# Order of the issue lists, masks ahead of the scores, and two stack transfers on ScalarE's queue

**Profiler page.** One profiled execution on the slowest core, in us unless ns is written; L12 is line 12 of the kernel. 1 busy time (PEld: TensorE's weight loads), 2 busy tenths in 40 slices (PEclk: granted clock), 3 DMA queues, 4 the chain that ended last, 5 costly groups with the idle time before them and its releaser, 6 DMA issues.

```text
span 74.0 us, 1903 instructions; the slowest of 8 cores (73.3 to 74.0 us)
## 1 busy us (share of the span) xinstructions
PE 65.4 (88%) x671; PEld 50.6 (68%) x676; DVE 51.4 (70%) x165; ACT 42.6 (58%) x126; POOL 32.0 (43%) x56
## 2 busy tenths in 40 slices
PE   4996994999999989989999999999899899899920
PEld 4994673598755744776776786775775779799910
DVE  0078985867599994993872453747989998867470
ACT  3943079695743038059826999648837577429200
POOL 5857940000000007998910049998053444344230
PEclk9999999999999999999999999999999999999999
DMA  0964188009340160000000000000000000000201
GB/s 2 254 103 147 27 207 280 9 0 323 111 142 9 69 219 0 4 9 0 0 13 4 0 0 4 9 0 0 0 0 0 9 0 0 0 0 4 71 20 50
DMA packets 3481, 3.89 MB, mean 53 GB/s; under 512 B 464, under 2 KB 2832, under 8 KB 3472
## 3 DMA queue, kind: packets, MB, share of 16 engines
q1 hardware_dynamic: 3328, 3.64, 16.9%
q10 hardware_dynamic: 144, 0.13, 0.5%
HBM read 1.90 MB, written 0.26 MB: 29 GB/s over the span
## 4 chain that ended last, share of the span: by engine, by line
PE 44%; DVE 37%; issue 5%; DMA 5%; ACT 4%; POOLq 1%; POOL 1%; DVEq 0%; ACTq 0%
DVE a_nmax L696 17%; DMA x_in<-in_x 5%; PE bank_d L1001 3%; PE bank_c L1001 3%; ACT q_exp L505 3%; DVE m_nmax L739 2%; PE bank_b L836 2%; PE bank_a L836 2%; PE bank_d L1083 2%; PE bank_a L983 2%; PE bank_a L974 2%; PE bank_b L1083 2%; PE bank_d L836 1%; PE bank_b L853 1%; PE bank_c L1065 1%
## 5 line engine op out<-in xcount | busy, mean ns | idle before, releaser
L435 POOL TENSOR_SCALAR W_neg<-W_sb,W_nthr 128x512 f32<-128x512 f32 x2 | 4.0, 2011 | 18.0 <-DVE W_nthr L621 18.0
L535 ACT ACTIVATE probs<-bank_a 128x512 f32<-128x512 f32 x9 | 5.4, 622 | 6.0 <-PE bank_c L974 3.0
L843 PE MATMUL bank_d<-ones 128*128 128x128 f32 x20 | 4.6, 429 | 1.0 <-DVE ones L609 1.0
L843 PEld LDWEIGHTS bank_d<-ones 128*128 128x128 f32 x20 | 4.3, 331 | 1.0 <-DVE ones L609 1.0
L445 POOL TENSOR_TENSOR p_rstd<-p_mv,power 128x1 f32<-128x1 f32 x4 | 2.2, 560 | 6.1 <-DVE p_mv L735 6.1
L696 DVE TENSOR_REDUCE a_nmax<-bank_c 128x2 f32<-128x512 f32 (+1 forms) x6 | 4.1, 682 | 1.0 <-PE bank_c L955 1.0
L974 PE MATMUL bank_a<-strips 32*128 32x128 f32 x36 | 4.7, 289 | 0.0
L696 DVE TENSOR_REDUCE a_nmax<-bank_b 128x2 f32<-128x512 f32 (+1 forms) x7 | 4.6, 681 | 0.1
L455 POOL TENSOR_TENSOR z_rstd<-z_mv,power 128x1 f32<-128x1 f32 x4 | 2.2, 548 | 4.8 <-DVE z_mv L784 4.8
L505 ACT ACTIVATE q_exp<-bank_b,q_bias,q_rstd 128x128 f32<-128x128 f32 x6 | 2.7, 461 | 2.4 <-DVE q_bias L650 2.4
L437 POOL TENSOR_SCALAR W_pos<-W_sb,W_thr 128x512 f32<-128x512 f32 x2 | 4.0, 2000 | 0.0
(11 more groups left out here) (271 smaller groups left out, 231.2 us busy)
## 6 DMA issues: line engine op xcount, KB each, us to landing
strips<-kq_parts SPq DMA_DIRECT2D x6, 256.0 KB, 2.6
W_sb<-in_W SPq DMA_DIRECT2D x1, 512.0 KB, 4.7
pfV_sb<-in_pfV SPq DMA_DIRECT2D x1, 320.0 KB, 5.1
pfKT_sb<-in_pfKT SPq DMA_DIRECT2D x1, 256.0 KB, 5.8
out<-x_out SPq DMA_DIRECT2D x4, 64.0 KB, 1.7
KT_sb<-in_KT SPq DMA_DIRECT2D x1, 192.0 KB, 3.3
V_sb<-in_V SPq DMA_DIRECT2D x1, 192.0 KB, 5.5
x_in<-in_x ACTq DMA_DIRECT2D x1, 128.0 KB, 3.3
```

The source lines that it names most:

```text
L435: nc.gpsimd.tensor_scalar(W_neg[:, i, :], W_sb[:, i, :], W_nthr[:, i:i + 1], 1.0, ALU.is_lt, ALU.mult)\
L535: nc.scalar.activation(dst, bank_of(s, f"col{u}", g)[:].rearrange("p (a b) -> p a b", a=G), ACT.Exp)\
L843: mm(A.d[:, 0:P], ones[:], ones[:], start=True, stop=True)
```

**Timings so far.**

| | us |
|---|---|
| median of 3 runs (lowest, highest) | 76.03 (75.53, 76.44) |
| the profiled execution | 75.76 |
| its span on the slowest core, and range over the cores | 74.0 (73.3 to 74.0) |
| busy: TensorE, VectorE, ScalarE, GpSimd | 65.4, 51.4, 42.6, 32.0 |

**Task.**

```python
def _layernorm(x, axis=-1, eps=1e-05): ...          # (x - mean) / sqrt(var + eps)
def pattention(x, K, V):                            # N = 128 keys (f: 512), C = 128
    a = jax.nn.softmax(C ** -0.5 * jnp.einsum('btc,nc->btn', x, K), axis=-1)
    return jnp.einsum('btn,nc->btc', a, V)
# attention block, x is (16, 256, 128), 16 heads of 8
h = layer_norm(x)
k, q, v = pattention(h, kK, kV), pattention(h, qK, qV), pattention(h, vK, vV)
o = causal_sdpa(to_heads(q), to_heads(k), to_heads(v))       # softmax over keys <= query
x = pattention(o, pK, pV) + x_in
x = pattention(layer_norm(x), fK, fV) + x
# feed forward: W1, W2 quantised to -1, 0, 1 by their mean absolute value
out = relu(x @ Wq1.T + b1) @ Wq2.T + b2
# whole
x = x + _layernorm(attention_block(_layernorm(x)))
x = x + _layernorm(feed_forward(_layernorm(x)))
```

**Change tried.**

- The mask matmuls of a bank come first (`start=True`), in steps of their own (`row_mask_first`, `col_mask_first`) placed in TensorE's list; the last score matmul of a bank then signals VectorE or ScalarE. The bias matmul of `down` is ahead of its wait for `relu1`.
- VectorE clears A's strips before it touches x, and normalises A before B.
- The high parts of k and q are sent to the strips from ScalarE's DMA queue, behind the exps of B; the low parts stay on SyncE's.
- SyncE's loads are ordered anew: V, pfV and the eight pieces of pK come last.
- GpSimd's list: `keep_x1` works from the centred `h_ln`; its four steps and the reciprocal deviations they use are ahead of both `quantize` steps, three of the four also ahead of A's first `proj_rstd`, and the weight threshold, which they wait for, is behind `proj_y` of A's first half on VectorE (it was ahead of B's maxima), as is `weight_sums` on TensorE.
- The lists of TensorE, ScalarE and VectorE and the bank list `USES` are reordered throughout. Of the named fillers of two matmuls each, six remain of eight, one of them behind the last step as before.

The diff, cut to its core (the bank list and the later parts of the lists are left out):

```diff
...
-            def stack_high(s):
+            def stack_low(s):
 
                 sp.wait_ge(*(dve_prep, act_prep)[s.n].at(f"strips_q{s.n}"))
                 sp.wait_ge(*s.act_k.at("high"))
                 sp.wait_ge(*s.act_q.at("high"))
-                stack(s, 0, slice(0, 4, 2))
-
-            def stack_low(s):
-
                 sp.wait_ge(*s.dve_k.at("low"))
                 stack(s, 1, slice(1, 3))
                 sp.wait_ge(*s.dve_q.at("low"))
...
             in_order([
-                (load_x, A), (load, KT_sb[:], KT, K_loaded), (load, V_sb[:].rearrange("p a c -> p (a c)"), V, V_loaded),
-                (load, pfKT_sb[:, NP:NP + NF], pfKT[:, NP:NP + NF], f_loaded), (load_pK,),
-                (load, W_sb[:].rearrange("p a c -> p (a c)"), W, W_loaded),
-                (load, pfV_sb[:].rearrange("p a c -> p (a c)"), pfV, pf_loaded), (load, b1_sb[:], b[:, 0:FC], b_loaded),
-                (load, b2_sb[:], b[:, FC:FC + C], b_loaded)])
+                (load_x, A), (load, KT_sb[:], KT, K_loaded),
+                (load, pfKT_sb[:, NP:NP + NF], pfKT[:, NP:NP + NF], f_loaded),
+                (load, W_sb[:].rearrange("p a c -> p (a c)"), W, W_loaded), (load, b1_sb[:], b[:, 0:FC], b_loaded),
+                (load, b2_sb[:], b[:, FC:FC + C], b_loaded), (load, V_sb[:].rearrange("p a c -> p (a c)"), V, V_loaded),
+                (load, pfV_sb[:].rearrange("p a c -> p (a c)"), pfV, pf_loaded), (load_pK,)])
 
             in_order([
-                (stack_high, A), (stack_low, A), (stack_high, B), (move_max, A, 0), (stack_low, B), (move_max, A, 1),
-                (move_max, B, 0), (move_max, B, 1), (store, A, 0), (store, A, 1), (store, B, 0), (store, B, 1)])
+                (stack_low, A), (stack_low, B), (move_max, A, 0), (move_max, A, 1), (move_max, B, 0), (move_max, B, 1),
+                (store, A, 0), (store, A, 1), (store, B, 0), (store, B, 1)])
...
             def keep_x1(s, t):
+                pool.wait_ge(*s.dve_ln.at(f"ln{t}"))
                 pool.wait_ge(*s.pool_x1.at("rstd"))
-                nc.gpsimd.tensor_scalar(s.x1[:, t, :], s.x_in[:, t, :], s.q_mv[:, t, 0:1], s.q_rstd[:, 0, t:t + 1],
-                                        ALU.subtract, ALU.mult).then_inc(*s.pool_x1.done(f"x1_{t}"))
+                nc.gpsimd.tensor_scalar(s.x1[:, t, :], s.h_ln[:, t, :], s.q_rstd[:, 0, t:t + 1], 1.0, ALU.mult, ALU.mult).then_inc(*s.pool_x1.done(f"x1_{t}"))
...
-                (qkv_rstd, A), (qkv_rstd, B), (clear_v, A), (clear_v, B), (make_centring,), (quantize, 0), (x1_rstd, B),
-                (x1_rstd, A), (keep_x1, A, 0), (keep_x1, A, 1), (proj_rstd, A, 0), (keep_x1, B, 0), (keep_x1, B, 1),
-                (quantize, 1), (proj_rstd, A, 1), (mix_rstd, A, 0), (proj_rstd, B, 0), (proj_rstd, B, 1),
+                (qkv_rstd, A), (clear_v, A), (qkv_rstd, B), (x1_rstd, A), (x1_rstd, B), (clear_v, B), (keep_x1, B, 0),
+                (keep_x1, B, 1), (make_centring,), (keep_x1, A, 0), (proj_rstd, A, 0), (keep_x1, A, 1), (quantize, 0),
+                (proj_rstd, A, 1), (quantize, 1), (mix_rstd, A, 0), (proj_rstd, B, 0), (proj_rstd, B, 1),
...
+            def stack_high(s):
+
+                act.wait_ge(*(dve_prep, act_prep)[s.n].at(f"strips_q{s.n}"))
+                act.wait_ge(*s.act_k.at("high"))
+                act.wait_ge(*s.act_q.at("high"))
+                act.dma_start(s.strips[0::SLOTS].bitcast(F32), s.kq_parts[:, 0:4:2, :].bitcast(F32))\
+                   .then_inc(s.stacked, 16)
...
-                (qkv_exp, A, 1, 'q'), (qkv_exp, A, 1, 'k'), (qkv_exp, A, 0, 'v'), (qkv_exp, B, 0, 'q'),
-                (qkv_exp, B, 0, 'k'), (qkv_exp, A, 1, 'v'), (k_prob_T, A), (q_prob_T, A), (k_high, A), (q_high, A),
-                (qkv_exp, B, 1, 'q'), (qkv_exp, B, 1, 'k'), (qkv_exp, B, 0, 'v'), (qkv_exp, B, 1, 'v'), (k_prob_T, B),
-                (q_prob_T, B), (k_high, B), (q_high, B), (weight_sums,), (max_T, A, 0), (centre_keys,),
...
+                (qkv_exp, A, 1, 'q'), (qkv_exp, A, 1, 'k'), (qkv_exp, A, 0, 'v'), (qkv_exp, A, 1, 'v'),
+                (qkv_exp, B, 0, 'q'), (k_prob_T, A), (q_prob_T, A), (qkv_exp, B, 0, 'k'), (k_high, A), (q_high, A),
+                (qkv_exp, B, 1, 'q'), (qkv_exp, B, 1, 'k'), (qkv_exp, B, 0, 'v'), (qkv_exp, B, 1, 'v'), (stack_high, A),
+                (k_prob_T, B), (q_prob_T, B), (k_high, B), (q_high, B), (stack_high, B), (centre_keys,), (max_T, A, 0),
+                (attn_exp, A, 0), (max_T, A, 1), (weight_sums,), (attn_out, A, 0), (attn_exp, A, 1), (attn_exp, A, 2),
+                (max_T, B, 0), (proj_o_T, A, 0), (proj_exp, A, 0), (max_T, B, 1), (attn_out, A, 1), (attn_exp, B, 0),
...
-                (make_ones,), (qkv_stats, B), (qkv_stats, A), (qkv_ln, A), (qkv_ln, B), (clear_strips, A),
+                (make_ones,), (clear_strips, A), (qkv_stats, A), (qkv_ln, A), (qkv_stats, B), (qkv_ln, B),
...
-                (k_low, B), (q_low, B), (attn_max, A, 0), (attn_max, A, 1), (attn_max, A, 2), (weight_threshold,),
-                (attn_max, B, 0), (attn_max, B, 1), (proj_o, A, 0), (attn_max, B, 2), (proj_max, A, 0),
-                (proj_rsum, A, 0), (proj_prob_T, A, 0), (proj_o, A, 1), (proj_y, A, 0), (proj_max, A, 1),
...
+                (qkv_bias, B, 0), (qk_prob, A, 0, 'k'), (qk_rsum, A, 1), (qk_prob, A, 0, 'q'), (qk_prob, A, 1, 'k'),
+                (qk_prob, A, 1, 'q'), (v_rsum, A), (qkv_max, B, 1), (qkv_bias, B, 1), (v_prob_T, A), (k_low, A),
+                (q_low, A), (qk_rsum, B, 0), (v_out, A), (qk_prob, B, 0, 'k'), (qk_rsum, B, 1), (qk_prob, B, 0, 'q'),
+                (qk_prob, B, 1, 'k'), (qk_prob, B, 1, 'q'), (v_rsum, B), (v_prob_T, B), (v_out, B), (k_low, B),
+                (q_low, B), (attn_max, A, 0), (attn_max, A, 1), (attn_max, A, 2), (attn_max, B, 0), (attn_max, B, 1),
+                (proj_o, A, 0), (attn_max, B, 2), (proj_max, A, 0), (proj_rsum, A, 0), (proj_prob_T, A, 0),
+                (proj_o, A, 1), (proj_y, A, 0), (weight_threshold,), (proj_max, A, 1), (proj_rsum, A, 1),
...
+            def row_mask_first(s, u):
+
+                t, js = ROW_QUADS[u]
+                keys = (t + 1) * P
+                pe.wait_ge(*pool_prep.at("row_mask"))
+                for g in range(G):
+                    await_bank(s, f"row{u}", g)
+                    heads = bank_of(s, f"row{u}", g)[:].rearrange("p (a b) -> p a b", a=len(js))
+                    mm(heads[:, :, t * P:keys], ident_bf[:], row_mask[:, 0:len(js), :],
+                       start=True, stop=False, skip_group_check=True)
+
             def row(s, u):
 
                 t, js = ROW_QUADS[u]
@@ -944,16 +959,11 @@
                 keys = (t + 1) * P
                 for n, j in enumerate(js):
                     for g in range(G):
-                        if n == 0:
-                            await_bank(s, f"row{u}", g)
                         strip = s.strips[STRIP * g:STRIP * (g + 1), j]
-                        mm(bank_of(s, f"row{u}", g)[:, n * keys:(n + 1) * keys], strip[:, 1, t * P:(t + 1) * P],
-                           strip[:, 0, 0:keys], start=n == 0, stop=False, skip_group_check=True)
-                pe.wait_ge(*pool_prep.at("row_mask"))
-                for g in range(G):
-                    heads = bank_of(s, f"row{u}", g)[:].rearrange("p (a b) -> p a b", a=len(js))
-                    mm(heads[:, :, t * P:keys], ident_bf[:], row_mask[:, 0:len(js), :],
-                       start=False, stop=True, skip_group_check=True).then_inc(*s.pe_row.done(f"row{u}_{g}"))
+                        last = mm(bank_of(s, f"row{u}", g)[:, n * keys:(n + 1) * keys], strip[:, 1, t * P:(t + 1) * P],
+                                  strip[:, 0, 0:keys], start=False, stop=j == js[-1], skip_group_check=True)
+                        if j == js[-1]:
+                            last.then_inc(*s.pe_row.done(f"row{u}_{g}"))
...
+            def col_mask_first(s, u):
+
+                pe.wait_ge(*pool_prep.at("col_mask"))
+                for g in range(G):
+                    await_bank(s, f"col{u}", g)
+                    mm(bank_of(s, f"col{u}", g)[:], ident_bf[:], col_mask[:].rearrange("p a b -> p (a b)"),
+                       start=True, stop=False, skip_group_check=True)
+
             def col(s, u):
 
                 keys, t = COL_QUADS[u]
                 pe.wait_ge(s.max_moved[t], 16)
                 for j in range(G):
                     for g in range(G):
-                        if j == 0:
+                        if j == 0 and keys < t:
                             await_bank(s, f"col{u}", g)
                         strip = s.strips[STRIP * g:STRIP * (g + 1), j]
                         last = mm(bank_of(s, f"col{u}", g)[:, j * P:(j + 1) * P], strip[:, 0, keys * P:(keys + 1) * P],
-                                  strip[:, 1, t * P:(t + 1) * P], start=j == 0, stop=keys < t and j == G - 1,
+                                  strip[:, 1, t * P:(t + 1) * P], start=j == 0 and keys < t, stop=j == G - 1,
```

(107 more changed lines are left out.)

11 lines of the change are left out of this document (removed).

**Forecast.** Bounds: a VectorE chain to the first exps, VectorE's score maxima beside a busy TensorE, then short chains waiting on VectorE, GpSimd and TensorE. Sum: 76.03 - 2.0 + 0.25 = 74.3 us, range 73.0 to 76.0.

**Outcome.** The kernel now needs 3.4% less time.

The changed kernel takes 73.37 us (median of 4 runs, 73.32 to 73.42) against 75.93 us of the kernel before (75.53 to 76.44): the ratio is 0.966, with a 95% interval of 0.960 to 0.972, so it is 2.6 us faster.

A forecast was written before the change was run, and what follows sets the result against it.

The forecast's parts named there:

- the opening: Up to the first exps: A's clears move into VectorE's wait for x, 1.8 us off the chain, about 1.3 us remaining.
- the masks: TensorE's mask matmuls cost the same time but fall into its waits; part of a joint 0.7 us gain.
- the 0.25 us for GpSimd: Behind A's first projection: two quantisations delay B's p_rstd, which VectorE wants for m_bias; costs 0.2 to 0.3 us.
- B's handover: Between A's and B's maxima: B's first scores ready when A's maxima end; part of a joint 0.7 us gain.
- ScalarE's queue: High parts sent behind B's exps; TensorE reaches A's scores only after B's q, so nothing was counted.
- The rival that made this 77.2 us: Threshold reaches GpSimd no earlier than 43.48, B's m_bias slips past 57: 77.2 us; slower by over 1% given 0.11.

**Why the prediction was right, and which of its terms were not.**

**Main cause, as measured.** The gain is mask matmuls moved into TensorE's waits. With the masks put back behind the scores and all else kept, the kernel took 75.42 us against 73.37: 2.05 of the 2.6 us gone. With the masks kept first but moved directly ahead of their scores it took 76.28 us, slower than before the change. So it is not that masks are first, but that a mask which needs no data can be put where TensorE would wait: TensorE idles 0.5 us between 20 and 50 us of the span, against 1.8 us with the masks behind and 2.7 us with them adjacent. The rest of the change is worth only 0.3 to 0.5 us without this (75.42 against 75.75 and 75.93 us, two medians of the kernel before). It does give a lead first: with the masks behind, B's first score maximum is at 27.60 us against 29.07 in the kernel before. But A's first m_bias, a VectorE step at the start of the tail, is at 47.62 against 47.60, so that the lead is lost again by there; with the masks in the waits it is at 45.38 us.

**The total.** The prediction said 74.3 us, range 73.0 to 76.0, faster; 73.37 us was measured, 2.6 us less where 1.7 was forecast. Direction and range held. That the sum came this near is in part luck: the opening was put too high by 0.8 to 1 us, the masks too low by more than 1 us, and the 0.25 us for GpSimd did not come.

**The opening, forecast 1.3 us.** The prediction saw that moving A's clears into VectorE's wait for x takes 1.8 us off the chain and that the logits then become the wait. The mechanism was right, the size was not: the first exp came 0.84 us earlier, and the opening steps alone gave 0.48 us in the kernel before (75.27 against 75.75 us) and 0.25 us in the changed one (73.62 against 73.37 us). Two things were missed. TensorE's ten warm matmuls run until 5.68 us, although A's normalised tile is ready near 4.4 us, and three more fillers of 1.20 us in all, which the change itself puts there, stand between its transposes and its logits. And most of the lead at the first exp is not the clears' at all: the bias step, a VectorE operation on 128x3 elements, took 0.83 us in the kernel before and 0.23 us after, since GpSimd's clear of `v_head` no longer runs beside it. With only the clears moved, in the kernel before, it still took 0.85 us; with only the clears put back, in the changed kernel, it took 0.25 us and the first exp was at 9.14 us, against 8.92 with them first and 9.76 before the change.

**The masks and B's handover, forecast 0.7 us.** That the masks fall into TensorE's waits was the right mechanism and was under-sized: they are worth 2.05 us, where 0.7 us stood for them and the handover together. The lead does grow by 0.7 us between A's first score maximum (1.06 us) and B's (1.79), but not by the masks: with them behind the scores the two maxima are at 19.76 and 27.60 us, as far apart (7.84 us) as in the changed kernel (19.46 and 27.28, 7.82 us). That part is the handover, and the lists offer a cause that no run tested alone: in the kernel before, B's first scores stood behind the transpose of A's last maxima in TensorE's list, and the changed list has them ahead of it. The masks pay 0.3 us ahead of A's first maximum and the rest behind B's, where the estimate no longer looked. Against the kernel with the masks behind, the changed one is 0.3 us ahead at B's first maximum, 0.8 at B's last row quad (a quad is one score step of four banks, with queries as rows in a row quad and keys in a column quad; 33.77 against 34.59), 1.5 at the first exp of B's first column quad (37.99 against 39.45) and 1.95 at A's first p_rstd (40.25 against 42.20). The largest of these steps is B's first column quad, whose 0.87 us of masks run while ScalarE copies the projection's input. The statement that the masks "cost TensorE the same time as before" held nearly (0.87 us for the four of that quad in the wait, 0.97 us behind the scores).

**GpSimd, forecast to cost 0.2 to 0.3 us.** The prediction held that the two quantisations of the weights, now behind A's first projection, would keep GpSimd busy until B's p_rstd (the reciprocal standard deviation behind the projection) came late for VectorE's m_bias (the bias of the exp of the next pattention block). This step failed. Its durations were right, but all of it came earlier than forecast: A's first p_rstd was 3.23 us earlier and not 2.5, the two quantisations ended at 52.42 us and not 53.2, m_rstd followed at once at 52.37 us and not 53.7, and B's p_rstd ran at 52.89 us and not 54.3. So it was done, at 53.43 us, just before VectorE wanted it: m_bias started at 53.63 us, behind a maximum that ended at 53.53 and a normalisation, with no wait in between, and m_rstd was used at 53.83 us. The chain of waits does not pass through GpSimd until the last normalisation of the kernel. The margin is narrow, 0.1 us between the end of B's p_rstd and the end of that maximum; at the forecast time (an estimate: 54.3 us and 0.55 us long) it would have held m_bias up by about 1.2 us. The rival that made this 77.2 us needed the threshold to reach GpSimd no earlier than 43.48 us; VectorE had it ready at 40.41 us, later than in the kernel before (28.05 us) but ahead of the first quantisation at 41.17.

**ScalarE's queue, forecast at nothing.** Right: with all stacks back on SyncE's queue the kernel took 73.41 us. The Trainium skill, in "DMA: Bandwidth & Descriptors", section "Issuing engines are not separate DMA queues", says that transfers started by different engines run on the same DMA engines and that only the issue time is saved; this run is in line with it, since the second queue saved nothing here, though no run times two transfers against each other.

What is left open: how the 0.3 to 0.5 us outside the masks divide, since the opening (0.25 us in the changed kernel) and the other reorderings were not all taken apart; whether the order of B's first scores and A's last transpose of maxima makes the 0.7 us of the handover; and whether fewer fillers in the opening would give more; that was not tried.

**What to carry to other kernels.**

An operation that needs no late input is worth as much as the idle time it can be moved into, and no more: look for the stretches where the engine waits for another one, and put it there. The order in which a result is accumulated matters apart from that. Where several banks are filled in turn and read one by one, work added ahead of all of them delays the first reader by the whole of it; work behind delays it by one share. When a clear or another step is taken off the chain, read what the next engine is doing at that moment before booking the gain, filler work included.
